# A new order of the step in the wide attentions: scores, fill, sums, turn, with the copies first on VectorE and ScalarE

## The diff under test

TensorE's step runs scores, output projection, fill, sums, transposes. The wait on the copies of step n-2 stands ahead of the sums and no longer ahead of the scores. VectorE and ScalarE begin their step with the copy of the transposes of step n-2; ScalarE's exponential in the step is that of step n and no longer that of n+1.

```diff
@@ TensorE
                     if exists(s - 1) and (live or n == 0):
                         pe.wait_ge(exp_done, s)
-                    if exists(s - 2) and (live or n == 0):
-                        pe.wait_ge(moved[0], s - 1)
-                        pe.wait_ge(moved[1], s - 1)
                     if live and (more or n < STEPS - 1):
...
                             scores(b, n + 1, s + 1)
-                    if exists(s - 1) and (live or n == 0):
-                        for kt in range(TB):
-                            for half in range(2):
-                                rows = slice(half * DH, (half + 1) * DH)
-                                mm = nc.tensor.transpose(t_ps[:, half, kt * DH:(kt + 1) * DH],
-                                                         probs[rows, (n - 1) % 4, kt * P:(kt + 1) * P],
-                                                         consts["ident_sb"][rows, rows])
-                                if kt == TB - 1:
-                                    mm.then_inc(turned[half], 1)
...
                     g, at = group_of(w, n, LEAD)
+                    if exists(s - 2) and (live or n <= 1):
+                        pe.wait_ge(moved[0], s - 1)
+                        pe.wait_ge(moved[1], s - 1)
                     if exists(g) and (live or at < 0):
...
-                        if j == 0:
-                            pe.wait_ge(moved[0], 4 * g + 4)
-                            pe.wait_ge(moved[1], 4 * g + 4)
-                            if exists(g - 1):
-                                pe.wait_ge(out_free, g)
+                        if j == 0 and exists(g - 1):
+                            pe.wait_ge(out_free, g)
...
                         if j == 3:
                             mm.then_inc(out_full, 1)
+                    if exists(s - 1) and (live or n == 0):
+                        for kt in range(TB):
+                            for half in range(2):
+                                rows = slice(half * DH, (half + 1) * DH)
+                                mm = nc.tensor.transpose(t_ps[:, half, kt * DH:(kt + 1) * DH],
+                                                         probs[rows, (n - 1) % 4, kt * P:(kt + 1) * P],
+                                                         consts["ident_sb"][rows, rows])
+                                if kt == TB - 1:
+                                    mm.then_inc(turned[half], 1)
@@ ScalarE
-                exp(0, 0, 0)
...
-                    if exists(s - 1) and (live or n == 0):
-                        act.wait_ge(turned[0], s)
-                        group, c = divmod((n - 1) % STEPS, 4)
+                    if exists(s - 2) and (live or n <= 1):
+                        act.wait_ge(turned[0], s - 1)
+                        group, c = divmod((n - 2) % STEPS, 4)
                         nc.scalar.copy(probsT[:, group % 2, :, c * P:c * P + DH],
                                        t_ps[:, 0, :].rearrange("p (k n) -> p k n", n=DH)).then_inc(moved[0], 1)
-                    if live and (more or n < STEPS - 1):
-                        exp(n + 1, s + 1, (n + 1) % STEPS // 4)
+                    if live:
+                        exp(n, s, n // 4)
@@ VectorE
+                    if exists(s - 2) and (live or n <= 1):
+                        dve.wait_ge(turned[1], s - 1)
+                        group, c = divmod((n - 2) % STEPS, 4)
+                        nc.vector.tensor_copy(probsT[:, group % 2, :, c * P + DH:(c + 1) * P],
+                                              t_ps[:, 1, :].rearrange("p (k n) -> p k n", n=DH)).then_inc(moved[1], 1)
                     if live and (more or n < STEPS - 1):
                         maximum(n + 1, s + 1)
-                    if exists(s - 1) and (live or n == 0):
-                        dve.wait_ge(turned[1], s)
-                        group, c = divmod((n - 1) % STEPS, 4)
-                        nc.vector.tensor_copy(probsT[:, group % 2, :, c * P + DH:(c + 1) * P],
-                                              t_ps[:, 1, :].rearrange("p (k n) -> p k n", n=DH)).then_inc(moved[1], 1)
```

## What the kernel has to compute

```python
# first wide attention: 16 heads with keys and values of their own
scores = einsum('bid,bjd->bij', q, k) * scale
probs  = softmax(scores, axis=2)
out    = einsum('bij,bjd->bid', probs, v)      # heads joined, @ Wo + bo, added to x
# second wide attention: 16 query heads, one shared head of keys and values
sim  = einsum('bnhk,bmk->bnhm', q, k) / sqrt(64)
attn = softmax(sim, axis=-1)
o    = einsum('bnhm,bmv->bnhv', attn, v)
out  = einsum('bnhv,dhv->bnd', o, output_proj) # added to x
```

## The kernel as it stood

| what | value |
|---|---|
| time, median of 3 runs | 4219.49 us (4208.89 to 4222.39) |
| the profiled execution: its time, its span | 4214.93 us, 4213.1 us |
| busy: PE, DVE, ACT | 3329.1 (79%), 2446.4 (58%), 1815.3 (43%) us |
| mean granted clock of TensorE | 0.897 of full speed |
| scores of the wide attentions, first and last maximum start | 2089.0 us, 4167.1 us |

### Its profile

How to read it: one execution, slowest core, us unless ns; L and a number is a source line. 1 busy time by engine, 2 the same in 40 slices (tenths; PEclk the granted TensorE clock), 3 DMA queues, 4 the chain that set the end, 5 groups by cost and what they waited for, 6 DMA issues and landing times. The chain is left out here.

```text
span 4213.1 us, 62583 instructions
## 1 busy us (share of the span) xinstructions
PE 3329.1 (79%) x22605; PEld 1660.2 (39%) x22609; DVE 2446.4 (58%) x4478; ACT 1815.3 (43%) x3296; POOL 355.0 (8%) x428
## 2 busy tenths in 40 slices
PE   3888825948999735674499999999899798888897
PEld 1333303521222224553244444444455344444443
DVE  6665895358777472333366665656533466666666
ACT  0555510013666502341266566556222455555553
POOL 2000510020000133612200000000000000000000
PEclk6999865877999867986699999999899899999998
DMA  2100100010000036804200000000000000000000
GB/s 69 36 31 7 42 0 0 1 48 23 24 24 13 1 126 192 237 8 145 78 11 9 9 11 11 11 11 6 16 15 10 26 11 11 11 11 11 11 11 13
DMA packets 120694, 141.54 MB, mean 34 GB/s; under 512 B 17512, under 2 KB 99449, under 8 KB 119161
## 3 DMA queue, kind: packets, MB, share of 16 engines
q1 hardware_dynamic: 100480, 112.50, 8.8%
q10 hardware_dynamic: 13824, 12.64, 1.1%
q0 software_dynamic: 6144, 12.86, 1.0%
HBM read 82.44 MB, written 37.75 MB: 29 GB/s over the span
## 5 line engine op out<-in xcount | busy, mean ns | idle before, releaser
L902 DVE TENSOR_REDUCE a_neg_max<-a_s_ps 128x1 f32<-128x1024 f32 x512 | 627.1, 1225 | 697.2 <-PE a_s_ps L764 697.2
L764 PE MATMUL a_s_ps<-a_keys,a_q_swap 64*128 64x512 f32 x1024 | 575.7, 643 | 90.5 <-DVE a_probsT L914 90.5
L764 PE MATMUL a_s_ps<-a_keys,a_q_own 64*128 64x512 f32 x1024 | 578.0, 645 | 75.3 <-DVE a_probsT L914 44.8
L869 ACT ACTIVATE a_probs<-a_s_ps,a_neg_max 128x1024 f32<-128x1024 f32 x512 | 570.5, 1114 | 117.2 <-DVE a_neg_max L902 117.2
L881 ACT COPY a_probsT<-a_t_ps 128x512 f32<-128x512 f32 x512 | 300.1, 586 | 600.9 <-PE a_t_ps L798 600.9
L845 PE MATMUL a_o_ps<-a_probsT,a_values 128*64 128x512 f32 x2048 | 550.2, 616 | 1.6 <-ACT a_sums L891 1.6
L798 PEld LDWEIGHTS a_t_ps<-all_ident,a_probs 64*128 64x128 f32 x8192 | 358.6, 140 | 253.9 <-issue 252.3
L326 DVE TENSOR_REDUCE a2m_part_max<-a2m_m_ps 128x1 f32<-128x512 f32 x512 | 320.0, 683 | 101.7 <-PE a2m_m_ps L313 98.3
L531 ACT ACTIVATE a2m_probs<-a2m_s_ps 128x512 f32<-128x512 f32 x512 | 278.5, 601 | 225.6 <-PE a2m_s_ps L363 218.4
L914 DVE COPY a_probsT<-a_t_ps 128x512 f32<-128x512 f32 x512 | 348.5, 681 | 2.2 <-PE a_t_ps L798 2.2
L798 PE MATMUL a_t_ps<-all_ident,a_probs 64*128 64x64 f32 x8192 | 349.4, 223 | 0.0
(11 more groups left out here) (441 smaller groups left out, 4576.9 us busy)
## 6 DMA issues: line engine op xcount, KB each, us to landing
a_q_swap<-a_q_own SPq DMA_DIRECT2D x64, 256.0 KB
f3q_slots<-f3qt_zeros SPq DMA_DIRECT2D x12, 816.0 KB, 10.1
f3ql_block_rows<-f3q_slots SPq DMA_DIRECT2D x36, 272.0 KB, 4.3
f3ql_w<-in_f_qkv_w ACTq DMA_DIRECT2D x72, 128.5 KB, 3.1
f3ql_w<-in_f_qkv_w SPq DMA_DIRECT2D x72, 128.5 KB, 3.2
f3q_results<-f3ql_result SPq DMA_DIRECT2D x36, 256.0 KB
a0m_qs<-a_q_parts SPq DMA_DIRECT2D x96, 48.0 KB
a0m_ks<-a_k_parts SPq DMA_DIRECT2D x32, 144.0 KB
```

Source lines behind the costliest of these rows:

```text
L764: mm = nc.tensor.matmul(s_ps[:, n % 2, half * W:(half + 1) * W], q[half], keys[b][half * DH:(half + 1) * DH, 0 if shared_keys else e, :], ...
L869: nc.scalar.activation(probs[:, n % 4, :], s_ps[:, n % 2, :], ACT.Exp, bias=neg_max[:, n % 4:n % 4 + 1], accum_out=den[:, at % 4, n % 4:n ...
L902: nc.vector.tensor_reduce(neg_max[:, n % 4:n % 4 + 1], s_ps[:, n % 2, :], AX_X, ALU.max, negate=True).then_inc(max_ready, 1)
```

## Measured

The edit saved 2.6% of the run time.

The changed kernel takes 4107.47 us (median of 4 runs, 4101.89 to 4110.38), against 4215.23 us for the kernel before beside it (4208.89 to 4222.39): a ratio of 0.9742, 95% interval 0.9721 to 0.9763, or 107.8 us less.

What follows compares the result with a forecast made beforehand. The prediction held TensorE to bound both wide attentions except for idle waiting on VectorE's copy. It put 256 steps at 0.51 us, 131 us, and summed 4219 - 134 = 4085 us, range 4068 to 4122.

Steps and rivals of the forecast that it cites:

- What bounds the kernel: Both wide attentions: TensorE bound, except 0.51 us idle in 3.14 us steps without a fill or output projection.
- The gain as 256 steps at 0.51 us, 131 us: Wide attentions' steps without fill or projection: 96 + 160 = 256 steps each lose 0.51 us of TensorE idle, 131 us.
- The copy should be in time: VectorE's copy, beside the next scores: its 0.68 us fits in the scores' 1.17 us, before the sums want it.
- small new waits at the sums: At the sums, above all after an output projection, VectorE's adds delay its copy; allowed for in the range, unsized.
- The sum of 134 us: Whole kernel: total saving of 134 us, taking 4219 us to 4085 us, with the work itself unchanged.
- I add nothing for the remaining 30 us of idle before the scores: TensorE before the scores: 30 us of idle ended by waits other than this copy; no change counted.
- The clock: the rival: Wide attentions: TensorE without pauses drops from clock 0.99 to 0.85, about 4385 us; chance of any slower result 0.03.

## Review

### Why the prediction was right, and what it over-counted

**The main cause of the outcome.** The kernel became 107.8 us faster because the next scores no longer wait for VectorE's copy of the previous transposes. In the 256 steps in which TensorE has neither a fill nor an output projection the loop was scores, maximum, copy, next scores, 3.14 us long, with 0.51 us of it TensorE idle; after the change the step is TensorE's own work, 2.63 us. The idle time before the scores that this copy ended went from 135.3 us to none, with 5.3 us new at the sums. Two runs show that it is the place of the wait. Moved alone, behind the scores, with every engine's order as before, it took the kernel to 4060.8 us. Put back ahead of the scores, with the new order kept, it took it to 4649.2 us (one run).

**What bounds the kernel: right.** TensorE was held to be the bound but for this hole; it went from 178 to 193 us busy in a stretch of 200 us.

**The gain as 256 steps at 0.51 us, 131 us: right in sum, though not quite in those steps.** Twelve of the 256 are not in the gain: ten hold the loop's jump, two are an attention's first. The other 244 gave back 123.1 us, 0.50 us each. Another 9.3 us came nearly all from steps of the first and last sections, where the pipeline fills or empties: by their place they have a fill or an output projection, but there they have none. All steps but those at the jump gave back 132.5 us together.

**"The copy should be in time": nearly.** It ends 0.15 us before the sums start, the delay that it had before the scores too, so it holds the sums up by about 0.06 us (1.07 us from scores to sums, 1.01 us from scores to other work). The prediction expected small new waits at the sums above all after an output projection, where VectorE's adds delay its copy. They did not come: a step without a fill takes 2.63 us behind a projection and 2.58 to 2.72 us elsewhere, and the six recorded waits at the sums, 5.3 us in all, lie behind the last scores of the two attentions. The copy is in time only because it heads VectorE's step: with the maximum first, the sums waited 2.02 us and the kernel took 5202.5 us.

**The sum of 134 us: over-counted by 26.** This is the step that failed: "I add nothing for the remaining 30 us of idle before the scores" took that idle as unchanged, and it grew from 30.5 to 42.4 us. Some 10 us of it, a wait for a transfer before the first scores of each attention, stayed. The rest lies at the 10 places where the loop jumps back: TensorE's idle there went from 2.04 to 3.21 us in the mean. The steps with the jump became 13.3 us longer together, and those behind them, where the clock is granted at its lower level more often, 5.0 us: 18.3 us. What does it is that the loop's body now ends with the transposes. In two kernels that differ only in whether sums or transposes come last, the step with the jump was 2.09 us over a usual step with the sums last and 3.47 us with the transposes last. Over all eight profiled kernels the mean idle at the jump is 1.73 to 2.12 us with the sums last and 2.98 to 3.31 us with the transposes last. That the four long matmuls are handed to the array early and cover the jump, which 16 short transposes don't, fits this and is argued, not measured. The Trainium skill, page Runtime: NRT & Kernel Launch, section Instruction fetch mechanics, says that a taken branch out of the fetched window has to wait for its target's code; no row here separates a fetch from the rest of the "issue" time.

Another 3.7 us went at the two ends of the attentions: copies and exponentials run one step later against TensorE, so there is more left to do behind the last scores. The four kernels with the transposes last, and the one with them ahead of the sums but the copies first, took 48.5 to 50.9 us from the last scores to the end of the span; the three with the old order of copies took 47.1 to 47.6. The last 6.0 us of the difference between the two profiled spans lie ahead of the first wide attention, in code that wasn't touched: over all eight profiled kernels its first scores start between 2078.9 and 2097.3 us, so this is scatter. With the 1.5 us between the 134 of the sum and the 132.5 of the steps, these parts make up the 29.5 us between the 134 forecast and the 104.5 of the two profiled spans; the medians differ by 107.8.

**The clock: the rival did not come.** The way to a slower kernel that the prediction named was that TensorE without pauses loses granted clock. With TensorE nearly without pauses the granted clock was 0.98 in 3600 to 3800 us, against 0.99 before. It was the other way round: the kernel whose sums waited 2.02 us in a step had 0.84.

### What to carry to other kernels

A wait belongs at the first instruction that needs it. Here the copy frees the buffer of the transposes, and the scores, which don't touch that buffer, waited for it; moving that one wait gave 157 us, while moving it and reordering three engines gave 108 (in the profiled spans, without the untouched time ahead of the attentions, 145 and 110). When a stage is a loop on the chip, look also at what the body ends with: with four long matmuls at its end TensorE stood idle about 2 us at the jump, with 16 short transposes about 3.2 us.

### What the runs showed that was not expected

- A tiny matmul of 128x64 weights cost 0.36 us a step between the 64-row scores and the 64-row transposes, and only 0.08 to 0.11 us next to the sums, which have the same 128x64 shape. The Trainium skill, page TensorEngine Tiling (Array Packing), section Key Properties, says that a change of tiling mode drains the engine; the trace agrees in this: in the first place the matmul adds two changes of mode, in the second none. No row shows the drain by itself.
- An increment of a semaphore as the carrier of a wait in TensorE's stream cost nothing measurable: scores to transposes is 0.96 us with it and without.
- Idle time of TensorE has two prices. With 0.91 us idle in every step (153.16 us busy in 200) the granted clock stayed at 1.00, and with 2.02 us in a step it was 0.84. Behind a 3.44 us pause at the loop's jump the next 3.5 us had 0.57, and a score matmul took 1.06 us for 0.59. In the kernel before, where these pauses were 1.75 to 2.23 us, the step behind was lengthened in that way at 6 of 10 jumps; behind a pause of 2.05 us the granted clock was 0.57 from 2531 to 2535 us.
